# The products of a group of transposed weights stand two groups behind its transposes, in place of one

**Profiler page.** The page is one execution under the profiler, slowest core; times in us unless marked ns, Lnnn a source line. Parts: engine busy times, 40 slices in busy tenths (PEclk is TensorE's granted clock), DMA queues, the critical chain, the costliest instruction groups (busy, mean ns, idle before and its releaser), DMA issues.

```text
span 2005.7 us, 41229 instructions; the slowest of 8 cores (1947.4 to 2005.7 us)
## 1 busy us (share of the span) xinstructions
PE 1467.7 (73%) x13071; PEld 902.6 (45%) x13133; DVE 829.1 (41%) x2084; ACT 851.2 (42%) x1591; POOL 262.3 (13%) x314
## 2 busy tenths in 40 slices
PE   0999946787777887787787877620809999739477
PEld 0444423454455565455555554410606656425244
DVE  2322134456566787787777776620000110101001
ACT  1333234567677676676676766400202222111011
POOL 5000000000000000000000000125313435304301
PEclk9988855568887789899999999965959999969789
DMA  9314265668889999897787766598996558998984
GB/s 187 77 42 130 73 115 147 177 207 245 251 284 282 292 279 269 256 271 247 234 238 225 235 191 214 121 176 184 102 104 140 118 119 158 181 193 167 178 149 118
DMA packets 233583, 369.65 MB, mean 184 GB/s; under 512 B 75439, under 2 KB 124751, under 8 KB 226210
## 3 DMA queue, kind: packets, MB, share of 16 engines
q1 hardware_dynamic: 193458, 260.85, 46.2%
q0 software_dynamic: 39920, 106.17, 30.2%
HBM read 411.27 MB, written 147.07 MB: 278 GB/s over the span
## 4 chain that ended last, share of the span: by engine, by line
PE 57%; issue 10%; DMA 9%; ACT 8%; another core or an unknown queue 7%; DVE 6%; POOL 1%; SPq 0%; DVEq 0%; ACTq 0%; POOLq 0%
PE ps_s L1017 11%; PE ps_t L868 9%; PE ps_s L892 7%; PE ps_s L912 6%; PE ps_y L935 6%; PE ps_t L995 5%; PE ps_y L995 5%; DMA w_sb<-w 4%; PE ps_s L950 3%; ACT pt_sb L654 3%; PE ps_s L887 3%; DVE pt_sb L654 2%; ACT p_sb L616 2%; ACT prv_sb L605 2%
## 5 line engine op out<-in xcount | busy, mean ns | idle before, releaser
L1017 PE MATMUL ps_s<-xb_sb,w_sb 128*128 128x256 bf16 x1920 | 221.1, 279 | 211.3 <-DMA xb_sb<-xs 159.5
L605 ACT CAST prv_sb<-ps_s 128x512 bf16<-128x512 f32 (+3 forms) x448 | 240.0, 537 | 308.1 <-PE ps_s L907 281.9
L644 ACT ACTIVATE hT_sb<-ps_s,b_sb 128x256 bf16<-128x256 f32 x240 | 100.7, 470 | 534.2 <-PE ps_s L1017 534.2
L616 ACT ACTIVATE p_sb<-s_sb,mx_sb 128x128 bf16<-128x128 f32 (+15 forms) x256 | 308.5, 1205 | 22.6 <-DVE mx_sb L735 18.2
L1017 PEld LDWEIGHTS ps_s<-xb_sb,w_sb 128*128 128x128 bf16 x1920 | 191.1, 100 | 240.6 <-issue 214.4
L735 DVE CUSTOM_DVE_ANT_0 s_sb<-ps_s,rel_sb,mx_sb 128x512 f32<-128x512 f32 (+3 forms) x384 | 248.5, 647 | 84.3 <-PE ps_s L912 81.0
L654 DVE COPY pt_sb<-ps_t 128x1024 bf16<-128x1024 bf16 (+7 forms) x427 | 253.2, 594 | 46.4 <-PE ps_t L868 36.1
L935 PE MATMUL ps_y<-v_sb,pt_sb 128*128 128x64 bf16 x2176 | 134.4, 199 | 179.6 <-ACT pt_sb L654 92.2
L848 DVE SCALAR_TENSOR_TENSOR xg_sb<-ps_t,meta_sb,xg_sb 128x512 f32<-128x512 f32 x30 | 22.4, 751 | 523.9 <-PE ps_t L997 381.8
L912 PE MATMUL ps_s<-k_sb,q_sb 64*128 64x512 bf16 (+3 forms) x640 | 234.4, 386 | 5.9 <-DVE mx_sb L735 5.0
L868 PE MATMUL ps_t<-eye_sb,p_sb 128*128 128x128 bf16 x2176 | 209.0, 237 | 4.1 <-ACT p_sb L616 3.0
(11 more groups left out here) (124 smaller groups left out, 1361.0 us busy)
## 6 DMA issues: line engine op xcount, KB each, us to landing
rs<-prv_sb SPq DMA_DIRECT2D x72, 512.0 KB, 4.6
bt_sb<-bm SPq DMA_DIRECT2D x72, 512.0 KB, 7.1
rel_sb<-rs SPq DMA_DIRECT2D x64, 576.0 KB, 5.3
bm<-p_sb SPq DMA_DIRECT2D x64, 576.0 KB, 5.5
xt_sb<-x SPq DMA_DIRECT2D x32, 512.0 KB, 7.2
w_sb<-w POOLq DMA_DIRECT2D x64, 256.0 KB, 6.6
x_spill<-xt_sb SPq DMA_DIRECT2D x16, 512.0 KB, 6.8
xs<-fill_sb SPq DMA_DIRECT2D x30, 260.0 KB, 4.5
```

The lines of the kernel that those rows point to most:

```text
L605: act.copy(prv(u, a, e), ps_s[k][:, 0:e - a]).then_inc(s_free[k], 1)
L616: act.activation(pw(u, 0, n), s_sb[:, u % 2 * T:u % 2 * T + n], AF.Exp, bias=neg_max(u, last), scale=-1.0, accum_out=sums(u)).then_inc(s_e ...
L644: act.activation(hT(n, m), ps_s[m // 2 % 4][:, m % 2 * 256:m % 2 * 256 + 256], AF.Relu, bias=b1_sb[:, q * 16 + m:q * 16 + m + 1]).then_inc ...
L1017: ins = pe.matmul(ps_s[m // 2 % 4][:, m % 2 * 256:m % 2 * 256 + 256], w1(q, kk, kk + 1)[:, m * 128:(m + 1) * 128], xb(n)[:, kk * 256:(kk + ...
```

**Old kernel.**

| | before |
|---|---|
| median of 3 runs | 1999.34 us (1984.03 to 2007.58) |
| profiled execution: time | 2007.28 us |
| profiled execution: span of the slowest core | 2005.7 us |
| spans of the 8 cores | 1947.4 to 2005.7 us |
| TensorE matmuls, busy | 1467.7 us (73%) |
| VectorE, busy | 829.1 us (41%) |
| ScalarE, busy | 851.2 us (42%) |
| copies to `pt_sb` (L654) | 427 on VectorE, 213 on ScalarE, between 275.7 and 1311.6 us |
| products (L935) idle until a copy: ScalarE's, VectorE's | 93.7 us (111 times), 84.3 us (136 times) |

**Reference program.**

```python
att = einsum('bhtd,bhsd->bhts', q, k) * scale + einsum('bhtd,tsd->bhts', q, embk[rel])
att = softmax(where(causal, att, -inf))
y = einsum('bhts,bhsd->bhtd', att, v) + einsum('bhts,tsd->bhtd', att, embv[rel])
x = x + y.reshape(B, T, C) @ w_proj
...
out = x + best_expert(layernorm(x)) * gate
```

**Modification.** Each time that a group's transposes are put into the list, the products of an earlier group follow. Before, it is the group just before; after, the group two before. At the end of the stage the last two groups' products follow one another. No instruction is added or dropped, and the buffers and banks stay as they are.

```diff
-    pending = None
+    pending = []
     for n in range(NV + Y_LAG + 20):
...
             if group:
                 order.append(("t", group, 0))
-                if pending:
-                    order.append(("av", pending, 0))
-                pending = group
+                if len(pending) == 2:
+                    order.append(("av", pending.pop(0), 0))
+                pending.append(group)
         if n == NV + Y_LAG:
-            order.append(("av", pending, 0))
+            order += [("av", group, 0) for group in pending]
```

**Outcome.** The kernel now needs 4.7% less time.

| | before | after |
|---|---|---|
| median, 4 runs each | 1998.11 us (1984.03 to 2007.58) | 1921.23 us (1893.46 to 1930.62) |
| ratio | | 0.9532, 95% interval 0.9403 to 0.9662 |
| products of the attention, first start to last start, 8 cores | 1019 to 1037 us | 932 to 955 us |

What follows compares the result with a forecast made beforehand. TensorE was taken to set the attention's pace, stopped by waits for copies: of 178 us half removed, 89 us, less 30 us given back, leaves about 59 us, so 1940 us, 1885 to 1990 in 8 of 10 cases.

Steps and rivals of the forecast that it cites:

- Removed wait: TensorE's products waiting for PSUM-to-SBUF copies of transposes: 178 us over the whole stage, half taken as removed, 89 us.
- Given back: 30 us of the 89 us lost again to copies waiting behind exponentials, the DMA engines and the clock.
- the forecast's 59 us: Net gain expected for the kernel: 89 us of removed waits less 30 us given back, about 59 us.
- The clock: TensorE's granted clock: part of the 30 us given back; a denser TensorE might draw a lower one.
- strongest way to the other side: Waits move to transposes, clock half way from 0.94 to 0.82 in 700 to 1250 us: about 2030 us; slower by over 1%: 0.08.
- The buffers: All three pt_sb buffers still suffice, since the product that frees one stands ahead of the transposes refilling it; no time given.
- The DMA engines: Already 0.85 to 0.88 busy up to 1000 us; part of the 30 us given back.

**Why the prediction was right, and where its sum was off.**

The main cause is TensorE's wait for copies of transposed weights from PSUM to SBUF, for which its order left too little time. Before, a group's products came after only one further set of transposes and idled 188 us for copies (core 0); two groups behind, they idle 0.2 us. With the new order kept and only that wait put back, the kernel took 2035.54 us against 2030.44 us of the kernel before on the same chip, ratio 1.0019 (0.9963 to 1.0075): the order itself brings nothing that these runs could measure, and the gain hangs on the time that it gives the copy. The changed kernel was measured on another chip, 1921.23 against 1998.11 us.

- Removed wait: the forecast took 178 us of copy waits and counted half of them as gained, 89 us, since a transpose into the same PSUM bank would meet the same copy about one group later. The mechanism was right: on core 0 the 258 waits of products (188 us) became 127 waits of transposes for copies (67 us), so 121 us of 188 went, more than half.
- Given back: it set 30 us for copies behind exponentials, the DMA engines and the clock together, and so came to 59 us; the attention gained 90 us on core 0 and the kernel 77 us in the medians. About 60 us came back, twice what was set, and mostly at a place that the forecast did not name: scores waited 49.2 us for VectorE (5.1 before) and transposes 20.3 us for exponentials (4.9 before). So of 188 us of waits only 56 to 62 us of idle time were won. That this is the forecast's 59 us is luck: one term was too small, the other too small by about as much, and they cancel.
- The clock was the term with the wrong sign: the forecast feared that a denser TensorE would be granted less, and named that as its strongest way to the other side. It was granted more: mean 0.90 against 0.88 over the attention, and the same matmuls took 756 us of busy time in place of 790. These 34 us are about what the forecast of 59 us fell short of the stage's 90. By the two mean clocks some 18 of them are the clock's (790 x (1 - 0.88 / 0.90); 9 to 26 by the rounding of the two figures); the rest is not told apart. The busy time does follow the wait: from the first to the last start of the products TensorE was busy for 784 to 804 us on the 8 cores before, 747 to 760 us after, and 789 to 801 us with the wait put back alone (on the other chip). The trace of before had pointed that way: on its slowest core, from 400 to 700 us the clock was 0.82 with 2616 matmuls, from 700 to 1000 us 0.93 with 2996.
- The buffers: that three buffers of transposed weights still suffice came true. Copies waited for products for 18.6 us on VectorE and 0.5 us on ScalarE, against 4.5 us before, small beside the 188 us.
- The DMA engines did not take the gain back. Their share rose from 0.78 to 0.85 over the attention of core 0, and the transposes' waits for loads from DRAM were 15.3 us against 13.1 us; the two stores to DRAM (of the relative parts and of the weights) are new in the chain that ended last, with 4% and 3%, so they have come nearer.
- ScalarE's copies are the costlier part, though they are a third of the 640. With the wait put back for them alone, the attention's products took 1011 to 1021 us, with VectorE's alone 963 to 996 us, with both 1036 to 1049 us, with neither (on the first chip) 932 to 955 us. TensorE was idle in that span for 240 to 248 us with ScalarE's waits alone and 238 to 249 us with both, as before (223 to 244 us), but for 181 to 207 us with VectorE's alone, as with neither (184 to 199 us): all of the idle time won hangs on ScalarE's copies. With VectorE's waits alone it is the busy time that is longer, 771 to 793 us against 747 to 760 us, for a reason that no run shows. That ScalarE's copies stand behind exponentials of 1.2 us mean in ScalarE's order is the likely reason; no run changed that order.

**What to carry to other kernels.**

Where one engine produces into PSUM, a second copies out and the first consumes the copy, look at what the first engine's order puts between its own producing and consuming: if the copies' engines wait longer for it than it waits for them, one more group of distance can buy the copy time at no cost in work, as it did here, provided that the buffer after the copy is deep enough and its consumer still stands ahead of the next write. Count as gain only the part of the wait that does not come up at the next shared thing (here the PSUM bank two groups on, and the other engine's score buffers): here 188 us of wait became 56 us of idle time saved. And split the wait by the engine that it is for, then compare TensorE's total idle time: here the waits for ScalarE's third of the copies were worth all of the idle time won, and those for VectorE's two thirds, taken alone, only came up elsewhere.

**What the hardware showed that was not expected.**

TensorE's granted clock rose with fewer gaps. Both kernels begin the attention at 0.50, the lower level of 1.2 GHz, with TensorE busy for 24 to 26 of the first 40 us (core 0, from 240 us). The stretches from 320, 360 and 400 us before:

```profile
320.00:360.00 40.00, 29.13 (x226) 16.10 (x224) 19.27 (x56) 21.24 (x53) 0.00 (x0) 0.63 0.66 172
360.00:400.00 40.00, 30.66 (x253) 17.86 (x250) 18.72 (x50) 23.81 (x60) 0.00 (x0) 0.68 0.70 188
400.00:440.00 40.00, 29.18 (x315) 18.68 (x315) 24.39 (x77) 26.54 (x63) 0.00 (x0) 0.88 0.90 243
```

and after:

```profile
320.00:360.00 40.00, 29.66 (x284) 18.44 (x283) 22.29 (x64) 27.05 (x66) 0.00 (x0) 0.80 0.75 225
360.00:400.00 40.00, 33.05 (x352) 21.72 (x351) 27.05 (x80) 30.73 (x75) 0.00 (x0) 0.80 0.80 243
400.00:440.00 40.00, 29.35 (x363) 19.71 (x362) 26.50 (x82) 29.73 (x66) 0.00 (x0) 0.96 0.85 243
```

TensorE's busy time per 40 us is not far apart, 29 to 33 us, but it does 352 matmuls where it did 253, and the clock is at 0.80 where it was 0.63 and 0.68, and at 0.96, nearly always the upper level of 2.4 GHz, where it was 0.88. With the wait put back alone (on another chip) the clock climbed slowly again: from 320 to 360 us it was 0.59 on all 8 cores, against 0.74 to 0.84 with the change. The Trainium skill says in "TensorE: Matmul & The Clock Gate", section "What's actually happening", that throttled is the default and that activity releases the throttle; the trace agrees, 0.80 against 0.68 in the stretch from 360 us, without and with the waits. The stretches do not hold the same work, since the changed kernel is ahead by then and its groups are longer; how much of the higher clock in one stretch is due to the missing gaps and how much to that, no run here tells apart.
